# Queries, gate biases and loads around the last attention of a two-layer kernel are rearranged

**Profile.** One profiled execution on the slowest core, in us unless ns is written; L12 is line 12 of the kernel. 1 busy time (PEld: TensorE's weight loads), 2 busy tenths in 40 slices (PEclk: granted clock), 3 DMA queues, 4 the chain that ended last, 5 costly groups with the idle time before them and its releaser, 6 DMA issues.

```text
span 849.7 us, 19610 instructions
## 1 busy us (share of the span) xinstructions
PE 726.1 (85%) x7127; PEld 487.1 (57%) x7127; DVE 594.9 (70%) x1451; ACT 463.1 (55%) x851; POOL 89.8 (11%) x87
## 2 busy tenths in 40 slices
PE   3748889888889976789989999977799989999995
PEld 3647888777778864386544443664354445445442
DVE  3669999877988988765445555756468568669652
ACT  3748888777878862522055551225635636744721
POOL 2011112111121110000122204200000000000000
PEclk9979999999999997867999999999899999999998
DMA  8996767999897307990123425799298787788400
GB/s 201 213 227 154 180 170 194 226 202 211 175 199 184 74 2 217 310 335 6 50 81 134 148 100 161 210 221 227 69 230 197 176 214 190 181 208 219 139 12 12
DMA packets 51503, 141.43 MB, mean 166 GB/s; under 512 B 10410, under 2 KB 28506, under 8 KB 44941
## 3 DMA queue, kind: packets, MB, share of 16 engines
q1 hardware_dynamic: 47974, 130.72, 62.9%
q0 software_dynamic: 3040, 9.96, 4.1%
q10 hardware_dynamic: 432, 0.01, 0.0%
HBM read 130.97 MB, written 9.70 MB: 166 GB/s over the span
## 4 chain that ended last, share of the span: by engine, by line
PE 31%; DVE 22%; DMA 20%; issue 10%; ACT 10%; SPq 4%; POOL 2%; DVEq 0%; ACTq 0%; POOLq 0%
DMA slots<-in_ctx_dram 20%; PE bank L721 10%; PE banks L721 10%; ACT hsh L477 4%; PE bank L751 4%; DVE work L1671 4%; PE banks L743 2%; ACT slots L464 2%; SPq L257 2%; DVE st L1328 2%; DVE wbT L1232 2%; SPq L289 2%; POOL slots L431 2%; PE bank L975 2%; DVE hsh L1671 2%
## 5 line engine op out<-in xcount | busy, mean ns | idle before, releaser
L464 ACT ACTIVATE slots<-banks 128x500 f32<-128x500 f32 x192 | 112.8, 595 | 57.0 <-PE banks L743 50.3
L743 PE MATMUL banks<-ident,slots 125*128 125x125 f32 x768 | 117.7, 282 | 19.9 <-DMA slots<-in_ctx_dram 19.9
L1671 DVE STREAM_TRANSPOSE work<-slots 128x768 f32<-128x768 f32 x96 | 84.4, 942 | 35.0 <-DMA slots<-in_ctx_dram 33.2
L477 ACT ACTIVATE hsh<-slots,wbT 128x1500 bf16<-128x1500 f32 x64 | 99.1, 1549 | 0.0
L743 PEld LDWEIGHTS banks<-ident,slots 125*128 125x128 f32 x768 | 85.1, 147 | 21.5 <-issue 18.5
L751 PE MATMUL bank<-identb,mq 128*128 128x128 bf16 x1152 | 81.6, 222 | 5.3 <-DVE mq L1232 3.9
L721 PE MATMUL bank<-slots,xnT 125*64 125x512 f32 x384 | 85.4, 601 | 0.0
L661 ACT ACTIVATE mq<-normed 32x512 f32 (+1 forms) x128 | 80.2, 626 | 3.0
L751 PE MATMUL bank<-identb,wbT 128*128 128x128 bf16 x1152 | 80.6, 220 | 0.6 <-DVE wbT L1232 0.5
L721 PE MATMUL banks<-work,mq 32*64 32x384 f32 (+1 forms) x1536 | 71.7, 487 | 7.9 <-issue 4.6
L751 PEld LDWEIGHTS bank<-identb,mq 128*128 128x128 bf16 x1152 | 69.7, 99 | 7.4 <-issue 3.6
(11 more groups left out here) (330 smaller groups left out, 1166.9 us busy)
## 6 DMA issues: line engine op xcount, KB each, us to landing
slots<-in_ctx_dram SPq DMA_DIRECT2D x14, 2464.0 KB
slots<-in_ctx_dram SPq DMA_DIRECT2D x16, 1344.0 KB
slots<-in_ctx_dram SPq DMA_DIRECT2D x16, 1120.0 KB
slots<-in_L_ffn_ew_dram SPq DMA_DIRECT2D x48, 256.0 KB, 5.0
slots<-in_ctx_dram SPq DMA_DIRECT2D x32, 224.0 KB
ys_rows<-xnT SPq DMA_DIRECT2D x22, 256.0 KB, 2.7
slots<-in_ctx_dram SPq DMA_DIRECT2D x14, 286.0 KB
slots<-in_ctx_dram SPq DMA_DIRECT2D x4, 896.0 KB
```

The costliest lines, as they stand in the source:

```text
L464: act.activation(ctxT[p][:, g // SG, (g % SG) * GW:(g % SG + 1) * GW], bank[m % 4][:, 0:GW], ACT.Copy).then_inc(s["tp_evac"], 1)
L477: act.activation(signs, ctxT[p][:, k, :], ACT.Sign, bias=edge[p][:, k:k + 1], scale=1.0, accum_out=past_edge[p][:, k:k + 1]).then_inc(s["p ...
L743: ins = pe.transpose(bank[m % 4][:, q * SP:(q + 1) * SP], slot[p][0:SP, 4 * (g % SG) + q, (g // SG) * P:(g // SG + 1) * P], ident[0:SP, 0:SP])
L1671: dve.transpose(turned[2 * (m % 4) + a], lines).then_inc(s["block_turned"], 1)
```

**Old kernel.**

| what | value |
| --- | --- |
| time, median of 2 runs | 852.15 us (849.04 to 855.26) |
| the profiled execution: time / span | 851.47 us / 849.7 us |
| mean granted TensorE clock | 0.946 of full |
| busy: TensorE, VectorE, ScalarE, GpSimd | 726.1, 594.9, 463.1, 89.8 us |
| moved by DMA | 141.43 MB, mean 166 GB/s |
| chain that ended last | PE 31%, DVE 22%, DMA 20%, issue 10%, ACT 10% |

**Computes.**

```python
x = x + channel_split_conv(layernorm(x), ctx)      # top-34 of 56 channels per feature, by rank over ctx, then gated
x = x + routed_ffn(layernorm(x))                   # 16 experts, 2 per token, plus a shared expert of width 256
x = x + cross_attention(layernorm(x), ctx)         # Q = x Wq + bq, K = ctx Wk + bk, softmax(QK/sqrt(512)) @ ctx
x = x + lora_ffn(layernorm(x))                     # base matrix plus 8 gated rank-16 adapters
```

```python
logits = xt @ router_w + router_b
scores = softmax(logits) + router_bias             # two of four groups, then the best two experts
y = sum_e gate[:, e] * ((silu(xt @ w1[e] + b1[e]) * (xt @ w2[e] + b2[e])) @ w3[e] + b3[e])
z = (silu(xt @ sw1 + sb1) * (xt @ sw2 + sb2)) @ sw3 + sb3
```

**Change tried.** It does several things. The four large matrices of the second layer are loaded after the last context of the search, no longer beside contexts 8 to 12. ScalarE copies the partial counts before its evacuations. The router makes the logits of two tiles at a time with its weights stationary, then turns them back. The table `at_pos` is built in four pieces after `at_block`. The first two attention slots are loaded once the gathered rows of four tiles have landed, and slots are loaded in thirds. The gate biases are computed with four matmuls on four row groups, each tile having a bank of its own. The product of the normalised rows with the bias vector is made on TensorE (`pair_qbk`) and no longer on VectorE (`q_part`). The queries' turned rows lie in a separate region, and the first attention step's spread of queries is interleaved with the queries; `qr` no longer shares its place with `mq`. TensorE's attention loop is unrolled in the program. The diff, cut:

```diff
@@ sync engine
+            def matrices():
+                weights(wq, ...); weights(wk, ...); weights(aw, ...)
+                lora_b()
+                weights(wb, ...)
-            beside = {3: constants, 8: lambda: weights(wq, ...), 9: lambda: weights(wk, ...),
-                      10: lambda: weights(wb, ...), 11: lambda: weights(aw, ...),
-                      12: lora_b, 13: small_weights, 14: row_weights}
+            beside = {3: constants, 12: small_weights, 14: row_weights, B - 1: matrices}
...
-                ctx_part(b, slot[n], slice(h * SJ // 2, (h + 1) * SJ // 2), cslot_loaded[n])
-            for t in range(T):
+                ctx_part(b, slot[n], slice(h * SJ // 3, (h + 1) * SJ // 3), cslot_loaded[n])
+            for t in range(T // 2):
                 sp.wait_ge(gathered[t], 32)
             for n in range(4):
                 if n == 2:
                     sp.wait_ge(s["combined"], T)
-                for h in range(2):
+                for h in range(3):
                     cslot_load(n, n, h)
...
-                        sp.wait_ge(s[("o_half", "o_done")[h]], 2 * i + p + 1 + 2 * h)
+                        sp.wait_ge(s[("o_third", "o_two_thirds", "o_done")[h]], 2 * i + p + (3 if h == 2 else 1))
@@ scalar engine, search
                 for hp in range(HALVES):
+                    partial_copy(b, hp)
                     if not last:
...
-                        evac(b + 1, 1 - p, 2 * hp)
-                    partial_copy(b, hp)
-                    if not last:
-                        evac(b + 1, 1 - p, 2 * hp + 1)
+                        for m in (2 * hp, 2 * hp + 1):
+                            evac(b + 1, 1 - p, m)
@@ scalar engine, queries
+            pair_root(0)
+            for g in range(T // 2):
+                pair_xT(g, 2 * g)
+                pair_q(g, qT[:, g], 2 * g, (0, 1))
+                if g < T // 2 - 1:
+                    pair_root(g + 1)
+                if g == 1:
+                    act.wait_ge(s["q_evac"], KD)
+                if g > 0:
+                    spread(0, bass.ds(0, 1), 0, g - 1)
+                pair_q(g, qT[:, g], 2 * g, (2, 3))
+            spread(0, bass.ds(0, 1), 0, QD - 1)
@@ tensor engine, router
-                    ins = mm(bank[0][:, t * E:(t + 1) * E], xnT[:, k, t * P:(t + 1) * P], rw[:, k, :], k == 0, k == KD - 1)
+                    ins = mm(bank[ROUTE_BANK[g // 2]][0:E, 2 * P * (g % 2):2 * P * (g % 2 + 1)], rw[:, k, :],
+                             xnT[:, k, 2 * g * P:2 * (g + 1) * P], k == 0, k == KD - 1)
...
+            for h in range(2):
+                ln_turn(1, range(4 * h, 4 * h + 4))
+                for g in (2 * h, 2 * h + 1):
+                    route_pair(g)
+                route_turn(h)
@@ tensor engine, gate biases and queries
+            def gate_bias(h):
+                for r in range(QD):
+                    lanes = slice(QR * r, QR * r + E + 1)
+                    mm(bank[4 * h + r], gateT[lanes, h * P:(h + 1) * P], eb3[lanes, :], True, False)
...
-                mm(o, gateT[:, t * P:(t + 1) * P], eb3[:, :], False, True).then_inc(s["y_done"], 1)
...
+            for g in range(T // 2):
+                pair_turn(g, 2 * g)
+                if g < 3:
+                    shared_out(5 + g)
+                if g == 3:
+                    pair_qbk(g, bank[0][:, 2 * g:2 * g + 2])
+                pair_q(g, 2 * g, range(KD))
...
-                    if j == SJ // 2 - 1:
-                        ins.then_inc(s["o_half"], 1)
+                    if j in (3, 7):
+                        ins.then_inc(s[("o_third", "o_two_thirds")[j // 4]], 1)
...
-            with pe.Fori(1, T // 2 - 1) as i:
+            for i in range(1, T // 2 - 1):
@@ vector engine
-            rt.link(dve.tensor_tensor(at_pos, ...))
             rt.link(dve.tensor_tensor(at_block, ...))
...
-            dve.sem_inc(s["slots_ready"], 1)
+            for c in range(0, 2 * T, 4):
+                dve.tensor_tensor(at_pos[:, c:c + 4], ...).then_inc(s["slots_ready"], 1)
...
-                    dve.scalar_tensor_tensor(out=q_part, in0=normed[:, t, :], scalar=1.0, in1=bank[5], op0=ALU.mult, op1=ALU.mult,
-                                             accum_out=qbk[:, t:t + 1]).then_inc(s["qbk_ready"], 1)
```

More of the change, by code:

```diff
@@ L142, in bass_xattn_ffn_layers @@
         tail = wbT[:, :, :].rearrange("p k n -> p (k n)")[:, SPAD:]
-        cand = sb("cand", [P, KD, C])
+        small_sizes = [KD * C] * 6 + [GR * GR + T * E, 2 * P + T * E + STEPS64 + NH + 2 + 2 * T, 5 * T * E]
+        small = sb("small", [P, sum(small_sizes)])
+        small_at = [sum(small_sizes[:n]) for n in range(len(small_sizes))]
+        parts = [small[:, a:a + n] for a, n in zip(small_at, small_sizes)]
+        qr = small[:, 0:KD * D].rearrange("p (k c n) -> p k c n", k=KD, c=QD)
+        cand = parts[0].rearrange("p (k c) -> p k c", k=KD)
         ladder = [sb("ladder", [P, KD, 16]), tail[:, KD * C:KD * C + KD * 16].rearrange("p (k n) -> p k n", k=KD)]
@@ L157, in bass_xattn_ffn_layers @@
         ones = sb("ones", [P, P])
[L158 to L161, removed]
+        lower = parts[6]
+        reset = parts[5]
+        eb3 = sb("eb3", [P, D])
+        route = parts[7]
         tri = route[:, 0:P]
@@ L197, in bass_xattn_ffn_layers @@
         top = hsh[:, 1024:1024 + KD * NS].rearrange("p (k n) -> p k n", k=KD)
-        sel = [sb(f"sel{n}", [P, KD, C]) for n in range(2)]
-        f1 = sb("f1", [P, KD, C])
-        f2 = sb("f2", [P, KD, C])
+        sel = [parts[3 + n].rearrange("p (k c) -> p k c", k=KD) for n in range(2)]
+        f1, f2 = (parts[1 + n].rearrange("p (k c) -> p k c", k=KD) for n in range(2))
+        gates9 = sb("gates9", [P, 2, 12])
         s1 = sb("s1", [P, KD])
@@ L221, in bass_xattn_ffn_layers @@
         ctxT = [late[:, SJ * D + s * KD * S:SJ * D + (s + 1) * KD * S].rearrange("p (k s) -> p k s", k=KD) for s in range(2)]
-        gateT = work[0:E + 1, 0:TOK]
+        gateT = work[:, 0:2 * P]
+        xT = spare[:, 0:1024].rearrange("p (k n) -> p k n", k=KD)
         q_part = work[:, 3072:3072 + D]
@@ L297, in small_weights @@
                 weights(rw[:, :, :], A["L0_ffn_router_w"].rearrange("(k p) n -> p k n", p=P))
-                weights(eb3[0:E, :], A["L0_ffn_eb3"])
-                weights(eb3[E:E + 1, :], row(A["L0_ffn_sb3"]))
+                for r in range(QD):
+                    weights(eb3[QR * r:QR * r + E, :], A["L0_ffn_eb3"])
+                    weights(eb3[QR * r + E:QR * r + E + 1, :], row(A["L0_ffn_sb3"]))
                 weights(route[:, :], A["route"])
@@ L321, in next_ctx @@
                 ctx_load(b, p, ctx_loaded)
[L323 to L327, removed]
-                      12: lora_b, 13: small_weights, 14: row_weights}
+            def matrices():
+                weights(wq, A["L1_xattn_Wq"].rearrange("(k p) n -> p k n", p=P))
+                weights(wk, A["L1_xattn_Wk"].rearrange("(k p) n -> p k n", p=P))
+                weights(aw, A["L1_ffn_A_w"].rearrange("e r d -> (e r) d"))
+                lora_b()
+                weights(wb, A["L1_ffn_W_base"].rearrange("(k p) n -> p k n", p=P))
+            beside = {3: constants, 12: small_weights, 14: row_weights, B - 1: matrices}
             for b in range(2, B):
@@ L580, in _ @@
                 ln_evac(1, range(4 * h, 4 * h + 4))
+                act.wait_ge(s["router_done"], 2 * h + 1)
+                act.activation(logitsT[:, 512 * h:512 * (h + 1)], bank[ROUTE_BANK[h]][0:E, :], ACT.Copy).then_inc(s["logits_out"], 1)
             act.wait_ge(s["gates_ready"], 1)
-            act.activation(lg2[:, :, :], lg[:, :, :], ACT.Exp).then_inc(s["logits_exp"], 1)
+            act.activation(lg2[:, :, :], lg[:, :, :], ACT.Exp).then_inc(s["logits_out"], 1)
             def shared_silu(n):
@@ L631, in pair_root, with pair_xT, pair_q @@
                 act.activation(lns[:, 2 * g:2 * g + 2], lnv[:, 2 * g:2 * g + 2], ACT.Sqrt).then_inc(s["ln_root"], 1)
[L633 to L636, removed]
+            def pair_xT(g, first):
+                for a in range(2):
+                    act.wait_ge(s["lnT_done"], 2 * T + 2 * g + a + 1)
+                    act.activation(xT[:, :, a * P:(a + 1) * P], bank[first + a].rearrange("p (k n) -> p k n", k=KD),
                                    ACT.Copy).then_inc(s["lnT_evac"], 1)
-            def pair_q(g):
-                act.wait_ge(s["qbk_ready"], 2 * g + 2)
-                for y in range(KD):
+            def pair_q(g, place, first, ys):
+                for y in ys:
                     act.wait_ge(s["q_done"], KD * g + y + 1)
-                    act.activation(qT[:, g, y, :], bank[6 + y % 2][:, 0:2 * P], ACT.Identity,
+                    act.activation(place[:, y, :], bank[first + y % 2][:, 0:2 * P], ACT.Identity,
                                    bias=uv[:, 1, y:y + 1]).then_inc(s["q_evac"], 1)
[L646 to L657, removed]
             def spread(pair, g, p, c):
@@ L683, in attention @@
                     tile_root(pair - 1)
```

(121 more changed lines are left out.)

42 lines of the change are left out of this document (17 added, 25 removed).

**Effect.** Faster: a run takes 3.2% less time than it did.

The changed kernel takes 825.38 us (825.16 to 825.61, 2 runs), 26.8 us less than before; the ratio is 0.968, with a 95% interval of 0.9593 to 0.9767. The profiled execution took 825.16 us.

What follows compares the result with a forecast made beforehand. Four stretches each had their own limit: context loads landing within a search step, the router's TensorE work and VectorE's table, DMA before attention, TensorE inside it. Gains 10 + 3 + 1.5 + 3.5 + 2 = 20 us, from 852 to 832, range 820 to 844.

Steps and rivals of the forecast that it cites:

- search: In the search: moving weight loads behind context 15 removes seven slow steps of 1.65 us, 11.5 us in all, counted as 10.
- router: In the router: 32 matmuls of about 0.23 us replace 64 of 0.214; less turning logits back and waits, 3 us gained.
- position table: Position table, 2.29 us on VectorE: TensorE can start after a quarter of it, 1.5 us gained.
- early loads: Before attention: first context loads start about 10 us earlier, saving no bytes but filling the DMA engines' idle third, 3.5 us.
- thirds: Inside attention: TensorE is already busy 33.53 of 35 us, so loading slots in thirds gives little, 2 us.
- ScalarE's order: In the search: ScalarE's new order of work was counted as nothing.
- the load still ends last: Before attention: VectorE loses eight products and queries end earlier, but the context load was still to end last; no size.
- The way to slower: Context loads starve the last gathers, delaying queries and slots, and ScalarE's waiting undoes the search's gain: about 860 us; slower 0.04.

**Why the prediction came out as it did.**

The forecast was 832 us within 820 to 844, from a sum of 20 us: search 10, router 3, position table 1.5, early loads 3.5, thirds 2. Measured: 825.38 us, a gain of 26.8. The main cause is the one it put first: the weight loads that left the search's queue are worth 11 to 12 us. Of the smaller terms, two brought nothing (position table and early loads, 5 us together), and gains that the sum did not hold came in their place: ScalarE's order in the search and an earlier end of the first attention step. That the total came within 7 us is in part luck: the misses went both ways.

**Weights out of the search's queue: right, and the main cause.** The step was that weight loads beside contexts 8 to 12 stand ahead of the next context's load, and that an undisturbed step is 16.6 us against 18.3. With the matrices alone put back among the contexts, the kernel took 837.33 us against 825.38, and the search from its second to its 16th selection 238.1 us against 227.2: 11 to 12 us of the gain, where 10 had been counted. The prediction spread the cost over seven steps of 1.65 us; in the trace before it sits in four (17.9, 20.2, 20.3 and 19.7 us). Moved behind context 15 the matrices cost little: that step took 18.1 us, and 16.2 to 17.4 in four other runs with the matrices at the same place. The Trainium skill (DMA: Bandwidth & Descriptors, Queues, rings and completion order) states that on each DMA engine descriptors are consumed in ring order; the trace agrees in the main, as with a 1 MB matrix issued right behind context 8, and another behind context 9, the steps that turn the contexts after them took 4 to 5 us longer. Behind context 10 such a matrix cost 1 to 2 us, and context 8 itself, with a matrix only behind it, came late by as much, which order alone does not explain.

**ScalarE's order counted as nothing: wrong, by 2 to 4 us.** With the old order alone put back, TensorE waited 22.5 us for the copies of the partial counts, and 15.2 with the new; each step is 0.33 us shorter, and the search took 2.3 us longer with the old order.

**Router: right in direction, larger than counted.** The step priced 64 matmuls at 0.214 us before and 32 at 0.23 us after, 6.3 us less by these figures, and 3 us with the turning back of the logits and its waits, which so stood at 3.3. The prices held (0.23 us each after), but the stretch got 5.2 us shorter. The turning back with its waits took 2.7 us. What the sum left out is TensorE's turns of the normalised rows beside these matmuls: 32 of them took 7.1 us before, at a granted clock of 0.50, and 5.6 us after, where the first 16 (3.6 us) still ran at 0.50 and the second 16 (2.0 us) at 1.00. This is read from the traces; no run put the old router back alone.

**Position table: the 1.5 us did not come.** The step was that TensorE starts on the first quarter of the table and no longer waits for all of it. From the router's maximum to the first gather the kernel became 1.1 us slower. TensorE began the table's matmuls 19.3 us after that maximum, where it had needed 18.1. VectorE's first quarter was there about 17.0 us after it (an estimate: 389.76 us of the span and a quarter of the 2.49 us for all four), but TensorE was not free: eight shared-expert matmuls ahead of the table's took 5.27 us where they had taken 3.25, at a lower clock (0.62 from 384 to 390 us, 1.00 for the same matmuls before). The step had counted only VectorE's side. This is read from the traces; no run isolated it.

**Early loads: wrong cause.** The step said that the idle third of the DMA engines would be filled, which happened in part (a share of 0.77 after in the stretch of the gathers, 0.64 before), and that "the load still ends last", which did not hold. With the loads again waiting for all eight tiles the kernel took 826.2 us, 0.8 more, and its scores began at 560.2 us of the span against 560.3, with the first gather at the same time. The first attention step's output nevertheless came 7.7 us sooner, counted from the first gather, so that the 3.5 us counted came in by luck, from elsewhere. What had set that step before was the queries, then ScalarE's spread of them (the copies that put the queries in the places from which the scores read them), in the timeline of the kernel before:

```profile
570.49 6.32 PE L721 MATMUL bank<-xnT,mq 128*128 128x224 f32 x32 [0.74 <-ACT xnT L636]
...
573.02 5.28 DVE L1671 STREAM_TRANSPOSE work<-slots 128x768 f32<-128x768 f32 x6 [4.94 <-DMA slots<-in_ctx_dram]
...
577.35 10.40 ACT L661 ACTIVATE mq<-normed 32x512 f32<-32x512 f32 x16
...
580.08 4.16 PE L721 MATMUL banks<-work,mq 32*64 32x384 f32 x96 [3.27 <-DVE hsh L1671]
...
589.18 4.91 PE L721 MATMUL banks<-work,mq 32*64 32x384 f32 x81 [3.02 <-issue]
```

The contexts were there at 573.0, but the first scores began at 580.1, behind the first four of the sixteen copies that started at 577.35. In the program the first scores need these four copies and two transposes, of which the second had ended at 574.8; the transpose that the profile names for the 3.27 us is a later one, which ended at nearly the same time as the fourth copy. With the spread alone put back behind the queries, the first output came 4.1 us later than in the changed kernel. The other 3.6 us are read from the traces: with the spread put back the scores began 1.0 us sooner after the first gather than in the kernel before, as the queries end about as much sooner, and ended 3.4 us sooner. Between lies the pause of 3.02 us ahead of 589.18, which that run does not have. It falls in the midst of the fifth of the scores' eight parts, where the program waits for no other engine, and the profile names nothing; its cause is open.

**Thirds: 2 us counted, about 3 in the trace.** The step was that TensorE is busy almost throughout attention, so that loading a slot in thirds can give little. With halves alone put back the seven steps between the first and the last output took 217.2 us, and 217.0 in the kernel before; with thirds it took 214.4, and 214.0 to 215.8 in other runs. VectorE waited 39.2 us for contexts with halves, 18.9 with thirds. The time with halves was 832.5 us, so the term may be larger.

**The way to slower did not come.** The gathers were feared to starve behind the loads. VectorE waited 4.5 us for gathered rows with early loads and 4.6 without; only with early loads in halves did it wait 9.7. The Trainium skill (DMA: Bandwidth & Descriptors, Queues, rings and completion order) states that each DMA engine takes turns between queues packet by packet; the trace agrees in that neither queue stood still: in three stretches of 3 us from 517 us of the span on, the packets of the contexts took 58.8, 98.0 and 72.6% of the DMA engines' time and those of the gathers 32.3, 9.1 and 30.1%. These shares do not show single turns.

No run isolates the gate biases on four row groups, the product with the bias vector on TensorE, or the unrolled attention loop.

**What to carry to other kernels.**

When a loop is paced by one load per step, price every other load in its queue by the steps that it lengthens, and compare the steps with and without such a load in the same trace; here that one comparison gave the main term within 2 us. And price a new order of work on an engine that the loop's main engine waits for: here it was counted as nothing and gave 2 to 4 us. Before giving a gain to an earlier transfer, list everything that the first consumer needs, with its end time: a wait put down to the transfer says nothing of the next operand; here the wait for the contexts ended at 573.0 us, and the copies of the queries on another engine at about 580. When a change may raise or lower TensorE's clock, price everything that TensorE does in the stretch, and not only the instructions that are changed: here the turns beside the router's matmuls gained 1.5 us, and untouched matmuls behind them lost 2.0.

**What the runs showed of the hardware.**

TensorE was busy for 16.94 of 17 us in the router before, turning tiles and running 16-column matmuls, and was granted 0.50 (1.2 GHz) there. In both kernels it had waited 3.2 us for VectorE just before. After the change, with 256-column matmuls, the first 16 turns ran at 0.50 (357 to 361 us) and what followed, the same turns among it, at 0.99 (361 to 374 us). No run separates the matmuls' shape from the rest.

The same kernel's start varies: the second selection of the search comes at 78.7 to 80.5 us in five traces of the changed kernel and its variants and at 77.2 in a sixth, and at 77.2 in the kernel before. No run explains it.

SyncE was held for 15.77 us by the issue of four loads of 64 KB that are cut into 64-byte runs (13.6 to 15.8 in the other runs), while a matrix of 1 MB took 0.40 us to issue. The cut is not the only thing that holds it: one load of 256 KB in long rows took 0.35 us to issue behind a single context and 7.07 behind a context and two matrices.
